# Attention and depthwise convolution on eight cores: another order of all work, VectorE's two-input sums moved, denominators in smaller groups

## What was changed

The list of jobs is built anew: reading a tile (qk_hi, qk_lo, v_out, turn_hi, turn_lo, proj_out) is a job of its own, placed some distance behind the matmuls; one maximum is placed at each score, and one more every eighth step; the places of projections, normalisation and splits are given as step numbers. VectorE no longer sums probabilities except in the last half: GpSimd sums two heads in one instruction. The sums run over four, two and two key tiles in most halves (four and four in three, all eight in the last two), with a denominator product for each. VectorE's share of the weighing for the convolution, the second image's normalisation, and the small operations of the normalisation chain go to ScalarE; the second image's xn splits and all attention splits go to GpSimd. Packing and the return of the reciprocals are issued per head.

```diff
-DEN_OF = 8
+ADD_HEADS = 2
+DEN_GROUPS = [(4, 2, 2)] * 5 + [(4, 4)] * 3 + [(4, 2, 2)] * 2 + [(8,)] * 2
-WINDOW_BANKS = ((0, 3, 1), (0, 4, 5, 1))
+WINDOW_BANKS = ((0, 3), (0, 4, 5, 1))
+DEN_FIRST = [KT * x + sum(sizes[:n]) for x, sizes in enumerate(DEN_GROUPS) for n in range(len(sizes))]
+DEN_LAST = [first - 1 for first in DEN_FIRST[1:]] + [LAST - 1]
...
-    spread(0, LAST - STEPS + MAX_END, maxima(MAX_AHEAD, HALVES * MAX_UNITS))
+    n = MAX_AHEAD
+    for u in range(LAST):
+        here = [(slot + 0.5) / HG for slot in range(HG)] + ([0.95] if u % MAX_EXTRA == MAX_EXTRA - 1 else [])
+        for at in here:
+            if n <= HALVES * MAX_UNITS:
+                place(u + at, *maxima(n))
+                n += 1
     for a in range(2, ALL):
-        start = STEPS * a - QK_AHEAD + (X_LATE if a == GROUPS else 0)
-        spread(start, start + 8, [job for i in range(4) for job in qk(a, i)])
-        place(max(start + 8, STEPS * (a - 1) + 1), ("pack", a))
+        spread_tiles(*QK_STEPS[a], tiles_qk(a))
+        for j in range(HG):
+            place(max(QK_STEPS[a][1] + 0.5, STEPS * (a - 1) + 1) + PACK_APART * j, ("pack", a, j))
...
-        den = [("den", min(summed, LAST - 1) // DEN_OF)] if (
-            summed > 0 and summed % DEN_OF == DEN_OF - 1 or u == LAST + PV_LAG - 1) else []
-        add = [("add", u)] if u < LAST and u % DEN_OF else []
+        den = [("den", DEN_IN[summed])] if summed in DEN_LAST else []
+        add = [("add", u)] if u < LAST and u not in DEN_FIRST else []
...
-        for piece, until in zip((head[0], head[1], product, head[2], head[3], den + add), UNTIL):
+        for piece, until in zip((head[0], head[1], product + den, head[2], head[3], add), UNTIL):
...
-UNTIL = (0, .25, .25, .5, .8, 1)
+UNTIL = (.25, .5, .5, .75, 1, 1)
+OUT_LAG = .25
+DEN_EARLY = .3
-RECIP_STEPS = 3
-PACK_STEPS = 4
+RECIP_STEPS = (3.5, 5)
+PACK_APART = 1
-MAX_END = 2
-QK_AHEAD = 26
-X_LATE = 1
-X_STATS, X_STATS_STEPS = 1, 9
-X_NORM_STEPS = 6
+MAX_EXTRA = 8
+QK_STEPS = {2: (4.5, 12.5), 3: (22, 32), 4: (38, 43.2), 5: (54.5, 59.5)}
+X_STATS = (0.5, 7)
+X_NORM = (13, 21.5)
+V_SECOND = (43.3, 50.5)
+PROJ_STEPS = ((50.5, 54.5), (60.5, 64.5))
+CONV_FROM = LAST - STEPS + 4
...
-def pool_heads(u):
-
-    return HG - 1 if u < DVE_ADDS_FROM else HG // 2
+def pool_adds(u):
+
+    if u in DEN_FIRST:
+        return 0
+    return HG // ADD_HEADS if u < DVE_ADDS_FROM else 0
...
-DVE_ADDS_FROM = LAST - STEPS + DEN_OF
+DVE_ADDS_FROM = LAST - KT
...
+        def add_up(e, u, n, done):
+
+            heads = slice(ADD_HEADS * n, ADD_HEADS * (n + 1))
+            total = probsum[:, 0, heads, :]
+            e.wait_ge(exp_done, u * HG + ADD_HEADS * (n + 1))
...
-            e.tensor_tensor(total, before, probs[:, u % PROB_RING, j, :], ALU.add).then_inc(done, 1)
+            e.tensor_tensor(total, before, probs[:, u % PROB_RING, heads, :], ALU.add).then_inc(done, 1)
...
+            def weigh(b, c):
+                wait_weigh(act, b, c)
+                for p in range(POOL_POINTS, POINTS):
+                    rows, zw_p, scale, shift_p = weighed(b, c, p)
+                    act.activation(zw_p, rows, ACT.Identity, bias=shift_p, scale=scale).then_inc(act_weighed, 1)
...
-                sp.dma_start(rden[:], den_rows.unsqueeze(1).to_broadcast([HG, D, QN])).then_inc(den_back, 16)
+                for j in range(HG):
+                    sp.dma_start(rden[D * j:D * j + D, :], den_rows[j:j + 1].unsqueeze(1).to_broadcast([1, D, QN])).then_inc(den_back, 16)
```

More of the change, by code:

```diff
@@ L96, in window_count, with on_dve, var_read, shift_done @@
     return (CT * b + ct) * WINDOWS_CT + w + 1
-GN_LINKS = [7, 8]
-MEAN_READ, VAR_READ, VAR_DONE = 2, 5, 6
+DEN_FIRST = [KT * x + sum(sizes[:n]) for x, sizes in enumerate(DEN_GROUPS) for n in range(len(sizes))]
+DEN_LAST = [first - 1 for first in DEN_FIRST[1:]] + [LAST - 1]
+DEN_IN = [w for w, (first, last) in enumerate(zip(DEN_FIRST, DEN_LAST)) for _ in range(first, last + 1)]
+GN_LINKS = [6, 6]
+MEAN_READ = 2
+def on_dve(b, i):
+    return b == 0 and i == 0
+def var_read(b, i):
+    return 5 if on_dve(b, i) else 4
+STATS_READY = [2, 1]
+def shift_done(b, i):
+    return var_read(b, i) + 1
 def schedule():
     side = [[] for _ in range(LAST + PV_LAG)]
[L108 to L118, removed]
+    def maxima(n):
+        done = n // MAX_UNITS
+        if n == HALVES * MAX_UNITS:
+            return [("max_rows", HALVES - 1)]
+        return ([("max_rows", done - 1)] if n % MAX_UNITS == 2 and done > 0 else []) + [("smax", n // SMAX, n % SMAX)]
     def qk(a, i):
@@ L123, in stats_x, with group_norm @@
     def stats_x(b):
-        return [("stats", b, 0, part) for part in range(CT * 2)] + [("gn", b, 0, 0), ("gn", b, 0, 1)]
+        return [("stats", b, 0, part) for part in range(CT * 2)]
+    def group_norm(b, i):
+        dev = [] if on_dve(b, i) else [("gn_dev", b, i)]
+        return [("gn", b, i, 0)] + dev + [("gn", b, i, 1), ("rstd", b, i), ("shift", b, i)]
     def norm_y(b):
-        return [("gn", b, 1, 0), ("gn", b, 1, 1), ("norm_weights", b)]
+        return group_norm(b, 1) + [("norm_weights", b)]
     def weigh_first(b):
@@ L132, in project, with turned @@
     def project(b, i):
-        return [("proj", b, i), ("stats", b, 1, i)]
+        return [("proj", b, i, g) for g in range(GROUPS)] + [("proj_out", b, i), ("stats", b, 1, i)]
+    def turned(b, c):
+        return [("turn", b, c), ("turn_hi", b, c), ("turn_lo", b, c)]
     def values(b, t):
-        return [("v", b, t)]
+        return [("v", b, t), ("v_out", b, t)]
     def conv(b, c):
@@ L141, in conv @@
         if c == 0:
-            jobs += [("turn", b, 0), ("turn", b, 1)]
+            jobs += turned(b, 0) + turned(b, 1)
         if c + 4 < CHUNKS:
@@ L145, in conv @@
         if c + 2 < CHUNKS:
-            jobs += [("turn", b, c + 2)]
+            jobs += turned(b, c + 2)
         jobs += [("conv", b, c)]
-        for done in (c - 2,) if c < CHUNKS - 1 else (c - 2, c - 1, c):
+        for done in (c - 1,) if c < CHUNKS - 1 else (c - 1, c):
             for w, rows in enumerate(ROWS_IN):
@@ L156, in divided @@
     def divided(x):
-        return KT * (x + 1) + DEN_LAG + RECIP_STEPS + (PACK_STEPS if x % QC == QC - 1 and x < HALVES - 1 else 0)
+        return KT * (x + 1) + DEN_LAG + RECIP_STEPS[x % QC]
     def place(u, *jobs):
@@ L168, in spread, with spread_tiles, tiles_qk, tiles_proj @@
             place(first + (at + 0.5) * (last - first) / len(jobs), job)
-    order = stats_x(0)
-    order[-1:-1] = [("split_weights", i) for i in range(W_FIRST)]
+    def spread_tiles(first, last, tiles):
+        each = (last - first) / len(tiles)
+        for at, (pieces, after) in enumerate(tiles):
+            start, room = first + at * each, each - OUT_LAG * len(after)
+            for n, job in enumerate(pieces):
+                place(start + n * room / len(pieces), job)
+            last_piece = start + (len(pieces) - 1) * room / len(pieces)
+            for n, job in enumerate(after):
+                place(last_piece + (n + 1) * OUT_LAG, job)
+    def tiles_qk(a):
+        return [(qk(a, i), [("qk_hi", a, i), ("qk_lo", a, i)]) for i in range(4)]
+    def tiles_proj(b, qc):
+        return [([("proj", b, i, g) for g in range(GROUPS)], [("proj_out", b, i), ("stats", b, 1, i)])
+                for i in range(CT * qc, CT * (qc + 1))]
+    order = stats_x(0) + [("gn", 0, 0, 0)] + [("split_weights", i) for i in range(W_FIRST)] + group_norm(0, 0)[1:]
     for at in range(XN_PARTS + XN_LAG):
@@ L179, in schedule @@
     order += [("split_weights", i) for i in range(W_FIRST, len(W_PARTS))] + [("split_proj",), ("tent",)]
-    order += [("qk", 0, 2 * h + i, ct) for h in range(QC) for ct in range(CT) for i in range(2)]
-    order += [("pack", 0)]
+    for h in range(QC):
+        for ct in range(CT):
+            order += [("qk", 0, 2 * h + i, ct) for i in range(2)]
+        order += [(name, 0, 2 * h + i) for i in range(2) for name in ("qk_hi", "qk_lo")]
+    order += [("pack", 0, j) for j in range(HG)]
     for t in range(V_FIRST):
@@ L183, in schedule @@
         order += values(0, t)
-    under = [job for t in range(V_FIRST, KT) for job in values(0, t)] + [job for i in range(4) for job in qk(1, i)]
-    ahead = maxima(0, MAX_AHEAD)
+    under = [job for t in range(V_FIRST, KT) for job in values(0, t)]
+    for i in range(4):
+        under += qk(1, i) + [("qk_hi", 1, i), ("qk_lo", 1, i)]
+    ahead = [job for n in range(MAX_AHEAD) for job in maxima(n)]
     for at, job in enumerate(ahead):
         order += [job] + under[at * len(under) // len(ahead):(at + 1) * len(under) // len(ahead)]
-    order += [("load_x", 1, 0, False), ("load_x", 1, 1, False)] + [("pack", 1)]
@@ L216, in schedule @@
-    spread(start - 6, start, weigh_first(0))
+    spread(X_STATS[0], X_STATS[1], second)
+    spread(X_STATS[1], X_STATS[1] + 3, group_norm(1, 0))
+    for at in range(XN_PARTS):
+        start = X_NORM[0] + at * (X_NORM[1] - X_NORM[0]) / XN_PARTS
```

(66 more changed lines are left out.)

239 lines of the change are left out of this document (125 added, 114 removed).

## The program it belongs to

```python
x = x + L0(_gn(x))        # attention: 12 heads of 32, 1024 tokens, 384 channels
x = x + L1(_gn(x))        # depthwise 11x11 convolution

# L0
xt = x.reshape(B, C, N).transpose(0, 2, 1)
qkv = jnp.einsum('bnc,oc->bno', xt, qkv_w)
q, k, v = ...                                  # (B, 12, 1024, 32) each
attn = jax.nn.softmax(jnp.einsum('bhnd,bhmd->bhnm', q, k) * SCALE, axis=-1)
out = jnp.einsum('bhnm,bhmd->bhnd', attn, v)
out = jnp.einsum('bnc,oc->bno', out, proj_w) + proj_b

# L1: kernels (384, 11, 11) = weights (384, 4 points) x 4 tents
out = lax.conv_general_dilated(x, kernels[:, None, :, :], window_strides=(1, 1),
                               padding=[(5, 5), (5, 5)], feature_group_count=384)

# _gn: 32 groups over channels and pixels, no affine part
```

## Baseline

| | |
|---|---|
| time, median of 3 runs | 655.96 us (654.29 to 656.99) |
| profiled execution | 652.16 us, span of its slowest core (core 1) 650.4 us |
| spans of the cores | 638.3 to 650.4 us |
| granted TensorE clock | 0.914 on core 1; 0.913 to 0.964 over the cores |
| busy: PE, DVE, ACT, POOL | 580.9, 526.0, 291.1, 431.7 us |

### One profiled run, no edit

One profiled execution on the slowest core, in us unless ns is written; L12 is line 12 of the kernel. 1 busy time (PEld: TensorE's weight loads), 2 busy tenths in 40 slices (PEclk: granted clock), 3 DMA queues, 4 the chain that ended last, 5 costly groups with the idle time before them and its releaser, 6 DMA issues.

```text
span 650.4 us, 8854 instructions; the slowest of 8 cores (638.3 to 650.4 us)
## 1 busy us (share of the span) xinstructions
PE 580.9 (89%) x2896; PEld 353.2 (54%) x2896; DVE 526.0 (81%) x845; ACT 291.1 (45%) x526; POOL 431.7 (66%) x413
## 2 busy tenths in 40 slices
PE   0689999998899999998999998887889998898997
PEld 0477545543345544453567454333335766567997
DVE  4948998798987989787686778997897968977774
ACT  1511355554555565553455643554446546511221
POOL 4500195783986889797384784795978979923650
PEclk9978888876688999997999997998889999998999
DMA  8053470006300070005300002600000010020001
GB/s 243 10 123 72 117 176 2 3 16 146 82 11 9 18 179 17 18 19 118 78 1 16 4 17 57 139 3 17 18 1 2 2 49 16 36 98 32 1 34 66
DMA packets 19490, 33.54 MB, mean 52 GB/s; under 512 B 6964, under 2 KB 8564, under 8 KB 19444
## 3 DMA queue, kind: packets, MB, share of 16 engines
q1 hardware_dynamic: 17700, 30.62, 19.3%
q10 hardware_dynamic: 1744, 2.36, 1.1%
HBM read 7.78 MB, written 3.15 MB: 17 GB/s over the span
## 4 chain that ended last, share of the span: by engine, by line
PE 54%; DVE 30%; issue 7%; DMA 3%; POOL 3%; ACT 2%; SPq 0%; DVEq 0%; ACTq 0%; POOLq 0%
DVE halfmax L1170 10%; PE score_t L766 10%; PE side L743 10%; PE acc_o L781 9%; DVE probsum L558 8%; PE side L840 6%; PE side L731 4%; PE side L715 4%; PE side L877 2%; DVE zw L601 2%; PE side L817 2%; DMA rden<-kp 1%; PE acc_d L797 1%; DMA y_first<-in_x 1%; DVE xn_lo L1147 1%
## 5 line engine op out<-in xcount | busy, mean ns | idle before, releaser
L943 ACT ACTIVATE probs<-score_t 128x512 f32<-128x512 f32 x384 | 214.7, 598 | 187.4 <-PE score_t L766 184.3
L558 POOL TENSOR_TENSOR probsum<-probsum,probs 128x512 f32<-128x512 f32 x210 | 291.8, 1421 | 8.9 <-ACT probs L943 8.8
L1170 DVE TENSOR_REDUCE halfmax<-side 128x1 f32<-128x512 f32 x384 | 245.2, 678 | 45.7 <-PE side L743 45.2
L743 PE MATMUL side<-kp,qp 96*128 96x512 f32 x384 | 165.2, 455 | 26.6 <-DVE halfmax L1170 23.0
L766 PE MATMUL score_t<-qp,kp 97*128 97x512 f32 x384 | 159.3, 456 | 5.1 <-ACT probs L943 5.0
L766 PEld LDWEIGHTS score_t<-qp,kp 97*128 97x128 f32 x384 | 76.8, 204 | 114.1 <-ACT probs L943 70.9
L743 PEld LDWEIGHTS side<-kp,qp 96*128 96x128 f32 x384 | 79.3, 207 | 79.5 <-DVE halfmax L1170 59.7
L781 PE MATMUL acc_o<-probs,v 128*32 128x512 f32 x768 | 114.3, 671 | 0.0
L558 POOL TENSOR_TENSOR probsum<-probs 128x512 f32<-128x512 f32 x35 | 49.7, 1446 | 84.6 <-ACT probs L943 47.4
L558 DVE TENSOR_TENSOR probsum<-probsum,probs 128x512 f32<-128x512 f32 x78 | 96.3, 1240 | 0.5 <-ACT probs L943 0.5
L1033 POOL TENSOR_TENSOR attn<-attn,rden 128x512 f32<-128x512 f32 x12 | 16.7, 1389 | 48.5 <-DMA rden<-kp 42.6
(11 more groups left out here) (160 smaller groups left out, 708.4 us busy)
## 6 DMA issues: line engine op xcount, KB each, us to landing
qp<-stage SPq DMA_DIRECT2D x72, 128.0 KB, 2.4
kp<-zw SPq DMA_DIRECT2D x72, 128.0 KB, 2.4
rden<-kp SPq DMA_DIRECT2D x11, 256.0 KB
attn<-in_x SPq DMA_DIRECT2D x4, 512.0 KB, 4.3
y_first<-in_x SPq DMA_DIRECT2D x3, 512.0 KB, 6.3
out_y<-y_first SPq DMA_DIRECT2D x3, 512.0 KB, 2.6
v<-in_x SPq DMA_DIRECT2D x3, 512.0 KB, 5.5
out_y<-v SPq DMA_DIRECT2D x3, 512.0 KB, 2.6
```

What stands on the lines that cost most here:

```text
L558: e.tensor_tensor(total, before, probs[:, u % PROB_RING, j, :], ALU.add).then_inc(done, 1)
L743: pe.matmul(ps[:], qp[0:3 * D, s, t // MT, j, t % MT * P:(t % MT + 1) * P], kp[0:3 * D, s, j, keys * QN:(keys + 1) * QN], start=True, stop ...
L943: act.activation(probs[:, u % PROB_RING, j, :], score_t[k % 2][:], ACT.Exp, scale=SCALE).then_inc(exp_done, 1)
L1170: dve.tensor_reduce(halfmax[:, half, col, keys:keys + 1], side[BANK["smax", a, k]][:], AX.X, ALU.max).then_inc(smax_read, 1)
```

## Expected

In attention TensorE (54% of the chain) and VectorE (30%) were taken to share the bound. The terms -45 + 19 - 6 + 9 gave -23 us, so 633 us, with 8 chances in 10 for 612 to 656 us.

## Measured

Change in run time: -4.0%.

The kernel after the change takes 630.35 us (median of 4 runs, 628.64 to 630.87) against 656.48 us for the kernel before on the same chip: 0.960 of it, 95% interval 0.9548 to 0.9653, or 26 us less. The forecast was 633 us, in a range of 612 to 656. Some executions have a die at a lower granted clock and take longer; a ratio that has an interval is of the others, and of the kernel with all sums over eight tiles only one execution of four is such (632.11 us; the rest took 642.09 to 657.91).

A forecast was written before the change was run, and what follows sets the result against it.

The forecast's parts named there:

- VectorE's relief: In attention, VectorE sheds 90.6 us of sums, 31 us of weighing and about 20 us of splits and normalising.
- 45 us of waits back: In attention, TensorE regains 45 us of the 54.8 us its weight loads show as waits for maxima.
- 19 us of products: On TensorE in attention, 29 denominator products replace 12; the 17 more, at 1.15 us each, add 19 us.
- 9 us of delays: GpSimd takes splits and two-head sums at 2.8 us each, so later probabilities wait now and then: +9 us.
- The new order: Evenly placed reads, shorter normalisation chains and per-head transfers may give 6 us, an estimate.
- denser matmuls might lower the granted clock: On TensorE, a lower granted clock under denser matmuls would eat a part of the gain; no size given.
- The rival that GpSimd becomes the pace: In attention, waits for maxima become waits for GpSimd's sums: 669 us; no own chance, slower by over 0.5% 0.15.

## Review

### Why the prediction was right in its number and wrong in its reason

**The time.** 633 us was forecast, 26 us under 656, and 630.35 was measured. The direction and the size are right, but the sum reached them by terms that the runs do not bear out, and that they cancel is luck. VectorE's relief with its price (45 us of waits back, 19 us of products and 9 us of delays paid) was put at 17 us; the moves between engines measured about 9. The new order was put at 6 us and measured about 17.

**The step that failed: that the gain is VectorE's relief from the probability sums.** The prediction took 45 us back for TensorE's waits for maxima because VectorE would no longer sum. It took them from the idle time of the weight loads, 54.8 us. Weight loads run beside matmuls; the matmuls themselves waited 22.4 us for maxima, and all idle time of TensorE in attention was 41.3 us, so 45 us of waits could not come back. After the change the matmuls waited 1.6 us. With only the sums given back, in their old form (one head an instruction, one head of four on VectorE, over eight key tiles), the changed kernel took 636.05 us, a ratio of 0.971 to the kernel before where the whole change has 0.960: the sums are worth about 1.1%, or 7 us. The new sums alone, put into the kernel before, made it slower, 1.013. With VectorE's work given back but for small operations of the normalisation (busy 82% of the span again) the changed kernel still took 633.0 us against 650.7, a ratio of 0.974, although its matmuls waited 21.1 us for maxima, as before the change. So about 2.6 of the 4.0% come from the new order with its transfers and shorter chains, and the moves between engines add 1.4% on top of it. The kernel before measured 650.7 and 646.2 us at two times on that chip, so this split is good to about half a per cent.

**Main cause of the outcome.** The main cause is the new order of the jobs, which takes long waits out of attention and with them the stretches at half clock (1.2 of 2.4 GHz) that followed. In attention (491.3 us before, 469.6 after) TensorE's idle time fell from 41.3 to 20.7 us and the time lost at half clock from 21.5 to 6.8 us, means of 8 cores. Gaps of over 1 us went from 11.8 to 4.8 a core. The largest single part is the stretch of eight steps from 72 to 79, the tenth of twelve: 45.0 us before, 32.4 after, and 16.8 us at half clock before, none after. The trace of before shows a chain there: reciprocals whose DMA was issued at 437.5 us and landed at 447, GpSimd 7.99 us idle for them, ScalarE's copy of the next denominators 3.70 us idle for GpSimd, TensorE 2.20 us idle for the exponentials behind that copy and 1.56 us for a maximum that VectorE could not make while it waited 4.25 us for ScalarE, and the granted clock at 0.66 in the ten microseconds after. ScalarE's wait is 12.2 us a core in all of the kernel before, 3.8 of it in this stretch, and zero in every kernel that had the new order, whose tenth stretch took 30.8 to 36.8 us; the four kernels in the old order took 42.7 to 45.0 us for it. With VectorE's work given back the kernel in the new order took 36.8 us for this stretch: TensorE's idle time there was 5.3 us against 8.7 before, and the loss at half clock 2.6 us against 8.6.

That the earlier place of the reciprocals and of the division is what removes the chain is read from the list and the traces. It was not run alone, and the same kernels differ in the step numbers, the shorter normalisation chain, the division of the output projection into three parts and the banks as well. How the gain splits among these stays open. Transfers per head are not faster: four took 9.3 us from the first issue to the last landing, one had taken 9.5. Ruled out as the cause are the even maxima (undone, from the kernel with 0.974: 0.975), even maxima and separately placed reads together (both undone: 0.978), and the step numbers by themselves (0.993).

**A term that was missing: the clock.** The forecast said that denser matmuls might lower the granted clock. For half speed the trace shows the opposite: most of its stretches came after waits, and they went with them, from 70 to 21 over the attention of 8 cores while gaps of over 1 us went from 94 to 38; it is 15 us of the difference in attention. Waits can't be priced by their own length here: the new sums alone cut the matmuls' waits for maxima from 22.4 to 18.7 us but made single ones up to 7.0 us long, the half-clock loss rose from 21.5 to 26.9 us, and the time rose with it. The Trainium skill's page "TensorE: Matmul & The Clock Gate", in its section "What's actually happening", says that the clock is gated by how busy the engine has been, with 1.2 GHz as the resting level and 2.4 GHz under work; by that rule, the traces agree outside the stretches at 0.81: granted 0.5 behind such waits and 1.0 elsewhere. The level of 0.81 was granted between about 44 and 204 us on some cores only, two of eight in the profiled execution before and four of eight after (5.3 and 12.2 us lost, means of 8 cores). Waits do not explain it, and whether denser matmuls bring it on is not shown.

**GpSimd as the pace.** Put at 2.8 us for two heads and 9 us of delay. A sum of two heads took 2.38 us, exponentials waited 0.6 us for sums and TensorE's denominator products 1.7 us, so the 9 us did not come. The rival that GpSimd becomes the pace does not hold for the change, but it is near: with all sums over eight tiles TensorE waited 10.9 us for sums, and the kernel took 632.1 us although 17 denominator products were gone.

**The products.** Forecast +19 us of TensorE work; 28 groups took 32.5 us in the attention stretch where eleven had taken 12.6. The term is right. Leaving them out does not pay all the same: with sums over eight tiles attention has 19 us less of busy time at full clock, but about 12 us more idle time and 14 us more lost at half clock.

### What to carry to other kernels

Where every engine goes through one list in order, look for the long waits of the bottleneck engine one by one and follow each back through the other engines' lists, down to the DMA that came late, and ask whether it was late by itself or by its place in the list. Here the new order was worth more (2.6%) than taking 135 us of work off VectorE, with what that added on other engines (1.4%). Read TensorE's waits from its matmuls; the idle time of its weight loads overstated them (54.8 against 22.4 us). Price a long wait of TensorE with the half-clock stretch behind it, and distrust an engine's busy share as the reason. A part of a tuned order that is tried alone in another order (sums 1.013, maxima 1.024) says little about its worth in its own.

### What the runs showed of the hardware

VectorE and GpSimd slow each other in sums of two SBUF tensors. On core 1 of the kernel before, 11 of VectorE's sums had no two-input operation of GpSimd beside them and took 670 to 781 ns; the 80 others had a median of 1253 ns. The durations by line, minimum, median and maximum in ns, of before (128x512) and of after (two heads, 128x1024; VectorE alone in the last half):

```profile
L558 POOL TENSOR_TENSOR probsum<-probsum,probs x210: 1260/1282/1794, 82.0 to 570.3; 128x512 f32<-128x512 f32 x105
L558 DVE TENSOR_TENSOR probsum<-probsum,probs x78: 670/1241/1859, 85.5 to 570.8; 128x512 f32<-128x512 f32 x78
```

```profile
L630 POOL TENSOR_TENSOR probsum<-probsum,probs x64: 2347/2382/2409, 82.4 to 507.4; 128x1024 f32<-128x1024 f32 x64
L630 DVE TENSOR_TENSOR probsum<-probsum,probs x12: 1208/1215/2306, 518.3 to 548.6; 128x1024 f32<-128x1024 f32 x12
```

While both engines sum, VectorE's 512 columns take anything from 670 to 1859 ns; when GpSimd no longer sums beside it, twice as many take a median of 1215. GpSimd's spread (longest less shortest) shrinks from 534 ns to 62. The Trainium skill's page "SBUF — State Buffer", section "SBUF: two separate sides", says that a VectorE instruction with two SBUF inputs and a GpSimd instruction that reads SBUF take a shared pair of ports in turn, each for a whole instruction; by that rule a VectorE sum waits for one whole GpSimd sum at most, and the longest, 1859 ns, agrees: it is less than the shortest of VectorE's and the median of GpSimd's together, 670 and 1282 ns.
